# Graph layer with residual and norm: 64-row message ranges in 64x32 tiles, another prologue, and x added by TensorE for all eight tiles

**Profiler page.** The page is one execution under the profiler, slowest core; times in us unless marked ns, Lnnn a source line. Parts: engine busy times, 40 slices in busy tenths (PEclk is TensorE's granted clock), DMA queues, the critical chain, the costliest instruction groups (busy, mean ns, idle before and its releaser), DMA issues.

```text
span 794.5 us, 26828 instructions
## 1 busy us (share of the span) xinstructions
PE 700.5 (88%) x9520; PEld 419.1 (53%) x9520; DVE 712.2 (90%) x2111; ACT 551.6 (69%) x1378; POOL 457.1 (58%) x500
## 2 busy tenths in 40 slices
PE   3378899999999999999999999999999999999962
PEld 3363355555555555555555555555555555555541
DVE  4667689999999999999999999999999999999985
ACT  0312357777777777777777877777777777787787
POOL 2887587655666665666575665665565657652000
PEclk9999999999999999999999999999999999999998
DMA  7242799999999999999899999999999999999894
GB/s 151 76 136 68 203 255 255 298 299 263 295 309 286 271 303 293 288 281 321 263 310 290 275 301 300 276 304 270 302 298 272 322 267 297 290 290 282 261 311 155
DMA packets 178676, 210.29 MB, mean 265 GB/s; under 512 B 19073, under 2 KB 107518, under 8 KB 178435
## 3 DMA queue, kind: packets, MB, share of 16 engines
q1 hardware_dynamic: 151879, 156.89, 66.1%
q0 software_dynamic: 12544, 25.72, 12.9%
q10 hardware_dynamic: 14112, 25.90, 9.0%
HBM read 128.20 MB, written 80.23 MB: 262 GB/s over the span
## 4 chain that ended last, share of the span: by engine, by line
PE 67%; DVE 14%; issue 9%; DMA 5%; ACT 3%; SPq 1%; POOL 0%; POOLq 0%; DVEq 0%; ACTq 0%
PE agg_ps L518 24%; PE mt_ps L554 12%; PE agg_ps L531 10%; PE c_ps L505 9%; DVE prod L633 8%; PE mt_ps L557 7%; PE m_ps L544 5%; DVE both L578 2%; DMA dst_tab<-dst_tail 2%; ACT on L610 2%; PE agg_ps L431 2%; DMA xn<-x 1%; DVE dif L579 1%; SPq L757 1%; DMA msg_scratch<-mrow 1%
## 5 line engine op out<-in xcount | busy, mean ns | idle before, releaser
L469 POOL DMA_INDIRECT xg<-x,src_tab x392 | 431.1, 1100 | 150.3 <-issue 131.4
L610 ACT ACTIVATE on<-ha_y,nmr,rstd 128x128 f32<-128x128 f32 x784 | 322.2, 484 | 105.5 <-DVE nmr L600 105.4
L633 DVE TENSOR_TENSOR prod<-xts,c_ps 128x512 f32<-128x512 f32 x490 | 327.1, 673 | 50.1 <-PE c_ps L505 48.7
L518 PEld LDWEIGHTS agg_ps<-win,mask 112*32 112x32 f32 x6272 | 215.3, 109 | 98.2 <-issue 88.2
L518 PE MATMUL agg_ps<-win,mask 112*32 112x128 f32 x6272 | 245.9, 274 | 0.0
L505 PE MATMUL c_ps<-ht,gsel_sb 128*128 128x512 bf16 x490 | 166.2, 390 | 36.4 <-DVE prod L633 36.3
L570 DVE BATCH_NORM_STATS2 st<-ha_y 128x6 f32<-128x128 f32 x784 | 160.4, 276 | 0.1
L672 DVE TENSOR_TENSOR mask<-iota_f,dloc 112x1024 f32<-112x1024 f32 x98 | 119.3, 1218 | 0.0
L482 POOL TENSOR_TENSOR dloc<-win,node_base 112x8 f32<-112x8 f32 x98 | 21.5, 219 | 164.3 <-DMA win<-msg_scratch 133.7
L531 PE MATMUL agg_ps<-xn,cst_sb 128*128 128x512 f32 x196 | 101.5, 599 | 10.5 <-DMA xn<-x 5.6
L554 PE MATMUL mt_ps<-prod,w_sb 128*32 128x512 f32 x784 | 104.8, 607 | 0.0
(11 more groups left out here) (68 smaller groups left out, 343.9 us busy)
## 6 DMA issues: line engine op xcount, KB each, us to landing
xn<-x SPq DMA_DIRECT2D x97, 512.0 KB
out<-on SPq DMA_DIRECT2D x97, 512.0 KB
win<-msg_scratch SPq DMA_DIRECT2D x392, 112.9 KB
msg_scratch<-mrow ACTq DMA_DIRECT2D x98, 258.0 KB
xg<-x,src_tab POOLq DMA_INDIRECT x392
ht<-harm_scratch SPq DMA_DIRECT2D x49, 60.0 KB
ha_y<-attrT SPq DMA_DIRECT2D x1, 1800.0 KB
harm_scratch<-hp SPq DMA_DIRECT2D x3, 600.0 KB
```

The lines of the kernel that those rows point to most:

```text
L469: pool.indirect_dma_start(out=xg[:, b, t, :], out_offset=None, in_=x[:, :], in_offset=bass.IndirectOffsetOnAxis(ap=src_tab[:, c:c + 1], ax ...
L518: last = nc.tensor.matmul(agg_ps[c * QN:(c + 1) * QN, j, :], mask[0:WE, ho, h * RN + c, col:col + QN], win[0:WE, w, h * RN + c, 0:P], star ...
L610: last = nc.scalar.activation(ot[:, j, :], yt[:, j, :], ACT.Identity, bias=nmr[:, sl, j:j + 1], scale=rstd[:, sl, j:j + 1])
L633: v.tensor_tensor(prod[:, h, c, :], xts[:, h, :], c_ps[c % 3][:, :], ALU.mult).then_inc(s_prod, 1)
```

**Timings so far.**

| | before |
|---|---|
| time, median of 3 runs | 803.45 us (799.27 to 803.82) |
| profiled execution, its own time | 796.28 us |
| span of the profile | 794.5 us |
| TensorE matmul busy | 700.5 us, 88% |
| VectorE busy | 712.2 us, 90% |
| ScalarE busy | 551.6 us, 69% |
| GpSimd busy | 457.1 us, 58% |
| DMA | 210.29 MB in 178676 packets, mean 265 GB/s |
| granted TensorE clock, mean share of full | 0.991 |

**Reference program.**

```python
def _L0_gnn_ref(x, edge_index, edge_attr, w0, w1, w2, w3, w4):
    i, j = (edge_index[0], edge_index[1])
    summand = _tensor_product(x[i], edge_attr, [w0, w1, w2, w3, w4])
    out = jax.ops.segment_sum(summand, j, num_segments=x.shape[0])
    return out / float(np.sqrt(NUM_NEIGHBORS))
edge_index = jnp.stack([src, dst])
x = _layernorm(x + _L0_gnn_ref(x, edge_index, edge_attr_9, ...), axis=-1)
return x
```

**Change tried.** A window covers 64 nodes and 64 message rows, so an octet has 16 windows in place of 8, 1024 rows in place of 896. They lie in two halves of the partitions, and the aggregation runs in 64x32 tiles, with matmuls of the two halves (which write different PSUM banks) taking turns. The mask has 128 x 512 elements in place of 112 x 1024. With RN = 2, a partition holds two consecutive nodes at a time, so x and out move in runs of 2 x 512 bytes in place of 4 x 512. PE_TILES = 8: TensorE adds x to both PSUM banks, ScalarE copies both out, and VectorE's add is gone; in an octet, both signals of the aggregation now come at its end. The store of out is issued by ScalarE's queue instead of SyncE's. In the prologue the histogram is replaced: for each of 17 boundaries of an octet a selection matmul brings the row of dst that holds the boundary, and VectorE and ScalarE count the entries below it; the edge numbers are split in three pieces, the first small, and the later pieces are made between the first slots; the first two slots' parts go straight into their tile.

```diff
 OT = 8
-HT = 2
-RN = 4
+WN = 64
+RN = 2
+HT = OT // RN
+RT = 2
 QN = 32
-WE = 112
+WE = 64
+NR = 128
+NP = OT * P // WN // 2
-PE_TILES = 4
+PE_TILES = 8
-PIECES = (slice(0, 4 * QE), slice(4 * QE, AP_COLS))
+PIECES = (slice(0, QE), slice(QE, 4 * QE), slice(4 * QE, AP_COLS))
-HB = 32
+DK = DP + 1
+NB = 2 * NP + 1
...
+        def harmonics_in(sp, t):
+            k, r, first = t // AR, t % AR, t % WINS
+            need(sp, s_coef, 5 * (t - 3) + 5 if t >= WINS else 0)
+            sp.wait_ge(s_hw, 16 * PARTS * (1 if k < 1 else 2 if k < 4 else 3))
+            sp.dma_start(ht[0:PARTS * COEF, first * QE:(first + 2) * QE].rearrange("j (t c) -> j t c", t=2),
+                         harm_d.rearrange("(j r) c -> j r c", r=AR)[:, r:r + 2,
+                                                                    k * QE:(k + 1) * QE]).then_inc(s_ht[first // 2], 16)
...
+        def rows_pe(pe, pairs):
+            for i in pairs:
+                for odd in (True, False):
...
+                    nc.tensor.matmul(row_ps(odd).rearrange("p j f -> p (j f)")[:, 0:DC + 1],
+                                     sel[0:DK, i if odd else NP + i, :], dhf[0:DK, :], start=True,
+                                     stop=True).then_inc(s_gr, 1)
...
+        def count_dve(dve, pairs):
...
+                v.tensor_scalar(less[0:NO, :], rows[:, 0:DC], cut[0:NO, i:i + 1], 0.0, ALU.is_lt, ALU.add,
+                                accum_out=inrow[0:NO, i:i + 1])
+                v.tensor_copy(full[0:NO, i:i + 1], rows[:, DC:DC + 1]).then_inc(s_cv, 1)
+        def count_act(act, pairs):
...
+                nc.scalar.activation(sign[0:NO, :], rows[:, 0:DC], ACT.Sign, bias=cut[0:NO, c:c + 1], scale=-1.0,
+                                     accum_out=inrow[0:NO, c:c + 1])
+                nc.scalar.copy(full[0:NO, c:c + 1], rows[:, DC:DC + 1]).then_inc(s_ca, 1)
...
-        def histogram_pe(pe, chunks):
-            for ch in chunks:
-                pe.wait_ge(s_oh, ch + 1)
-                for c in range(HCH):
-                    last = nc.tensor.matmul(pro_ps[0:HB, 0:HB], oh[:, ch % 2, 0, :, c], oh[:, ch % 2, 1, :, c],
-                                            start=(ch == 0 and c == 0), stop=(ch == DC // HCH - 1 and c == HCH - 1))
-                last.then_inc(s_hist, 1)
...
             pe.wait_ge(s_mask, o + 1)
-            for j in range(OT):
-                h, col = j // RN, j % RN * QN
-                if j == PE_TILES:
-                    need(pe, s_yv, o)
-                for c in range(RN):
-                    last = nc.tensor.matmul(
-                        agg_ps[c * QN:(c + 1) * QN, j, :], mask[0:WE, ho, h * RN + c, col:col + QN],
-                        win[0:WE, w, h * RN + c, 0:P], start=(j >= PE_TILES),
-                        stop=(j == PE_TILES - 1 or j >= PE_TILES), tile_position=(0, c * QN))
-                if j % RN == RN - 1:
-                    last.then_inc(s_agg, 1)
+            for jj in range(OT // RT):
+                for b in range(RT):
+                    j = b * (OT // RT) + jj
+                    h, r = j // RN, j % RN
+                    if j == PE_TILES:
+                        need(pe, s_yv, o)
+                    for c in range(4):
+                        k = (h * 4 + c) % OT
+                        last = nc.tensor.matmul(
+                            agg_ps[c * QN:(c + 1) * QN, j, :],
+                            mask[b * WN:b * WN + NR // RT, ho, k, r * QN:(r + 1) * QN],
+                            win[b * WN:b * WN + NR // RT, w, k, 0:P], start=(j >= PE_TILES), stop=True,
+                            skip_group_check=(j < PE_TILES), tile_position=(b * WN if RT > 1 else 0, c * QN))
+                    if j % (OT // 2) == OT // 2 - 1:
+                        last.then_inc(s_agg, 1)
 
         def pe_add_x(pe, o):
...
-            nc.tensor.matmul(agg_ps[:, 0:PE_TILES, :], ident, xn[:, xo:xo + PE_TILES, :], start=True, stop=False)
+            for j in range(0, PE_TILES, OT // 2):
+                nc.tensor.matmul(agg_ps[:, j:j + OT // 2, :], ident, xn[:, xo + j:xo + j + OT // 2, :], start=True,
+                                 stop=True, skip_group_check=True)
...
                 need(act, s_norm, o - 3)
-                act.wait_ge(s_agg, 2 * o + 1)
-                nc.scalar.copy(y[:, o % WINS, 0:PE_TILES, :], agg_ps[:, 0:PE_TILES, :]).then_inc(s_y, 1)
+                for j in range(0, PE_TILES, OT // 2):
+                    act.wait_ge(s_agg, 2 * o + 1 + j // (OT // 2))
+                    last = nc.scalar.copy(y[:, o % WINS, j:j + OT // 2, :], agg_ps[:, j:j + OT // 2, :])
+                last.then_inc(s_y, 1)
...
-                for i in range(OT // 2):
-
-                    sp.dma_start(win[0:WE, w, 2 * i:2 * i + 2, :],
+                for i in range(NP):
+                    b, k = 2 * i // OT * WN, 2 * i % OT
+                    sp.dma_start(win[b:b + WE, w, k:k + 2, :],
                                  msg_d[bass.ds(los[i] + (P - WE), 2 * WE), :].rearrange(
                                      "(t p) d -> p t d", p=WE)).then_inc(s_win[w], 16)
```

More of the change, by code:

```diff
@@ L108, in build @@
         hp = [sb(f"hp{i}", [AP_ROWS, AP_COLS], BF16) for i in range(PARTS)]
[L110 to L124, removed]
+        dh = sb("dh", [P, DC + 1], I32)
+        dhf = sb("dhf", [P, DC + 1])
+        prev = sb("prev", [P, 1])
+        edges = sb("edges", [P, NB, NO])
+        upto = sb("upto", [P, NB, NO])
+        sel = sb("sel", [P, NB, NO])
+        cut = sb("cut", [P, NB])
+        less = sb("less", [P, DC])
+        sign = sb("sign", [P, DC])
+        inrow = sb("inrow", [P, NB])
+        full = sb("full", [P, NB])
+        lo_f = sb("lo_f", [P, NB])
+        lo_i = sb("lo_i", [P, NP], I32)
+        bound = sb("bound", [P, 1])
+        bad = sb("bad", [P, DC])
+        bad2 = sb("bad2", [P, 3, NP])
         badc = sb("badc", [P, 2])
         flag = sb("flag", [1, 1], I32)
-        lo_row = sb("lo_row", [1, HB * HB // 2], I32)
+        lo_row = sb("lo_row", [1, NO * NP], I32)
         idx = sb("idx", [P, WINS, QT], I32)
@@ L139, in build @@
         dloc = sb("dloc", [P, 2, OT])
-        mask = sb("mask", [P, 2, OT, P])
+        mask = sb("mask", [P, 2, OT, WN])
         xn = sb("xn", [P, WINS * OT, P])
@@ L158, in build @@
         pro_ps = agg_ps[:, OT - 1, :]
-        s_zero = sem("s_zero")
+        s_dz = sem("s_dz")
+        s_tz = sem("s_tz")
+        s_wz = sem("s_wz")
+        s_hz = sem("s_hz")
+        s_dh = sem("s_dh")
         s_cst = sem("s_cst")
+        s_src = sem("s_src")
+        s_dst = sem("s_dst")
+        s_tail = sem("s_tail")
         s_gsel = sem("s_gsel")
-        s_hz = sem("s_hz")
         s_w = sem("s_w")
-        s_wz = sem("s_wz")
         s_wsc = sem("s_wsc")
[L168 to L172, removed]
+        s_ha = [sem(f"s_ha{i}") for i in range(len(PIECES))]
         s_hc = sem("s_hc")
@@ L176, in build @@
         s_hw = sem("s_hw")
-        s_dh = sem("s_dh")
+        s_iota = sem("s_iota")
+        s_iof = sem("s_iof")
         s_q = sem("s_q")
[L179 to L182, removed]
+        s_sel = sem("s_sel")
+        s_gr = sem("s_gr")
+        s_cv = sem("s_cv")
+        s_ca = sem("s_ca")
+        s_lo = sem("s_lo")
+        s_sort = sem("s_sort")
         s_bad = sem("s_bad")
@@ L253, in prologue_sp @@
[L253 to L263, removed]
+            attr_in(sp, 0)
@@ new lines, in prologue_sp @@
+            sp.wait_ge(s_tz, 1)
+            sp.dma_start(src_tab[0:E_TAIL, full_cols:full_cols + QT], src_tail[:, :]).then_inc(s_tail, 16)
+            sp.dma_start(dst_tab[:, 0:full_cols], dstT[:, :]).then_inc(s_dst, 16)
+            sp.dma_start(dst_tab[0:E_TAIL, full_cols:full_cols + QT], dst_tail[:, :]).then_inc(s_dst, 16)
+            attr_in(sp, 1)
+            attr_in(sp, 2)
+            sp.wait_ge(s_hz, 1)
+            for part in range(PARTS):
+                for t in range(2):
+                    if part < 2:
+                        sp.wait_ge(s_hc, part + 1)
+                    else:
+                        sp.wait_ge(s_hl, 1)
+                    sp.dma_start(ht[part * COEF:(part + 1) * COEF, t * QE:(t + 1) * QE],
+                                 hp[part][t:AP_ROWS:AR, 0:QE]).then_inc(s_ht[0], 16)
@@ L273, in harmonics_sp, with prologue_dma_act, pad_sp @@
                     sp.wait_ge(s_hl, i + 1)
[L274 to L278, removed]
+                sp.dma_start(harm_d[part * AP_ROWS:(part + 1) * AP_ROWS, PIECES[i]],
+                             hp[part][:, PIECES[i]]).then_inc(s_hw, 16)
+        def harmonics_in(sp, t):
[5 more added lines that the diff above has]
+                                                                    k * QE:(k + 1) * QE]).then_inc(s_ht[first // 2], 16)
+        def prologue_dma_act(act):
+            act.wait_ge(s_dz, 1)
+            act.dma_start(dh[0:DP, 1:DC + 1], dst.rearrange("(p c) -> p c", c=DC)).then_inc(s_dh, 16)
+            act.dma_start(dh[1:DK, 0:1], dst.rearrange("(p c) -> p c", c=DC)[:, DC - 1:DC],
```

(189 more changed lines are left out.)

157 lines of the change are left out of this document (70 added, 87 removed).

**Forecast.** The prediction took the DMA engines, 96.1% filled by packets, to decide: 803 us plus 67 us for DMA less 42 us for the prologue gave 828 us, stated as 825 us, range 768 to 850.

**Effect.**

| | before | after |
|---|---|---|
| time, median | 801.95 us (799.27 to 803.82, 4 runs) | 1002.88 us (998.25 to 1004.77, 4 runs) |
| ratio to before | | 1.25, 95% interval 1.244 to 1.2561 |
| span of the profile | 794.5 us | 1001.7 us |
| weight loads of the first and last add of x by TensorE start at | 96.5 and 778.9 us | 89.8 and 986.0 us |
| TensorE, VectorE, ScalarE busy | 88, 90, 69% | 77, 60, 62% |

The account below looks back on a forecast made before the run.

Parts of the forecast that it names:

- DMA decides, +67 us: In the steady slots, smaller and more packets cost 0.89 us a slot, less slack 0.68 us, times 98: +67 us.
- TensorE nearly cancels, -0.2 to +0.3 us a slot: On TensorE, the second add of x costs 0.86 us; 64x32 tiles save up to half of an aggregation of about 2 us.
- The prologue gives 42 us: In the prologue, the 12.86 us histogram chain goes; first add of x at about 54 us, not 96.53: -42 us.
- The other side: Packets cost by bytes, DMA no bound, TensorE's loop stays 7.16 us, prologue gain stands: about 765 us; faster by over 1%: 0.33.

**Why the prediction was wrong.**

The prediction was 825 us with a range of 768 to 850; the kernel took 1002.9 us. The direction came out right by luck: the reason given for it, the DMA engines, was not what made the kernel slower, and the size was wrong.

**The main cause is the time that SyncE needs to issue the window transfers.** SyncE is the engine whose instruction stream issues the loads of windows and of x. The change doubles the window transfers to 8 an octet (1024 nodes, the work of one slot), and an issue of the new form (2 x 64 rows) takes 0.60 us in place of 0.34. With the register work a transfer comes every 0.8 us, and with the load of x, the load of coefficients and the load of window starts SyncE's stream fills the 9.2 us slot; it waited for others 5.7 us between 100 and 900 us, where the kernel before let it wait some 2.2 us in each slot. Cutting the window transfers of the kernel before into eight, with the same bytes and nothing else of the change, took it from 800.5 to 975.5 us. Putting four transfers with the same bytes into the changed kernel took that from 1002.9 to 905.7 us; keeping eight in a form that issues in 0.47 us took it to 916.2 us.

**The step that failed: the sum left out SyncE.** It went through TensorE, VectorE and the DMA engines, and took the doubled transfers only as 128 more rows of packets, 4.6 us of DMA engine time a slot. The profile before held the numbers: issues of 0.34 us that came every 0.53 us with their register work, and 2.2 us of waiting a slot in SyncE's stream. Four more at that price are 4 x 0.53 = 2.1 us, all of its slack. At 0.8 us, eight take 6.4 us where four took 2.1; less the 0.5 us of the store of out, which moved to ScalarE's queue, that is 3.8 us more, 1.6 us beyond the slack, or some 155 us in 98 slots, of the 214 us by which the stretch between the first and the last add of x grew. The other loads of the stream became longer too (the issue of x from 0.49 to 0.67 us in the mean, the load of window starts from 0.85 to 1.04), some 36 us more. That the issue would take 0.60 us could not be read from the window transfers before; that an issue can was visible in the prologue, where nine of the eleven weight loads took 0.58 to 0.64 us.

**DMA decides, +67 us: wrong here.** The prediction took the DMA engines for full and charged the change for smaller and more packets. The packet's price was about right: after the change the queue that stores out and messages spent 24.8 us x 16 / 7358 = 54 ns on packets of 1174 bytes, where a 1 KB packet had been put at 53 ns. But the engines' share fell to 81%, and with x and out moved in 2 KB runs again the kernel still took 998.8 us. The reading that 96% of 16 engines leaves no room failed too: with four window transfers and x added by TensorE for four tiles only, the packets' times added up to 110% and the kernel took 811.5 us. There the same bytes and packets went through in slots of 7.28 us, against 7.04 us before, so the DMA engines force at most 0.24 us a slot, or 24 us. DMA stands in the chain of that kernel (28% between 100 and 700 us), so the term may be real; its size was not measured by itself.

**TensorE nearly cancels, -0.2 to +0.3 us a slot: the times fit, the order was missed.** In the changed kernel with four window transfers the 64 matmul passes of the aggregation took 1.25 us, in place of 1.75 + 0.09 + 0.22 = 2.06 us; the add of x took 1.96 us in place of 0.86. The sum is +0.3 us. The Trainium skill, TensorEngine Tiling (Array Packing), Theoretical Speedup, gives up to twofold for a dimension of at most 64; this case's trace gives 2.06 / 1.25 = 1.65.

What the sum did not see is that ScalarE can now copy the banks only after the end of the aggregation, that the next add of x waits for both copies, and that with ScalarE's other work in program order this makes a loop of 8.4 us. Adding x by TensorE for four tiles again, on top of four window transfers, took the kernel from 905.7 to 811.5 us, so this second cost is worth some 90 us there. It adds nothing visible to the change as timed, since SyncE's stream is longer still; undoing the add alone in the changed kernel was not run.

**The prologue gives 42 us: it gave 6.7.** The 42 us were an estimate without a sum, more than three times the one piece (12.86 us) that it named. The first add of x came at 89.8 us in place of 96.5, not at 54. Three pieces stand in the new chain: the weights' loads, which ScalarE issues until 9.0 us and which land at 24.2 us; the row matmuls, 11.70 us and more, one for each of 17 boundaries; and the third piece of the edge numbers, which ScalarE and VectorE split by turns from 62.4 to 71.5 us (2.87, 3.44 and 2.76 us). Removing a piece of 12.86 us from a chain says what may go, not what comes up next.

**The other side**, 765 us if DMA were no bound and TensorE's loop stayed: DMA was no bound in the change as timed, but SyncE's stream was, and behind it the loop of TensorE and ScalarE.

**What to carry to other kernels.**

Before splitting a transfer, sum up what its issuing engine's stream needs in a slot, issues at their measured price plus register work, and compare it with what that stream waits; only that slack is free. In these runs an issue's price belonged to its form, so take it from a row of the same form or measure it first. When work moves to an engine with time to spare, follow the order too: a copy that can only start at the end of the product and must end before the next one is a loop, whatever the busy shares say.

**What the runs showed of the hardware.**

The issue of a transfer by SyncE took, in the median: 0.34 us for 2 x 112 rows of 516 bytes, 0.45 us for 2 x 48, 0.60 to 0.61 us for 2 x 64 and for 4 x 64, and 0.47 us for 64 runs of 1032 bytes. It goes neither with the bytes nor with the number of runs (2 x 112 rows hold more of both than 2 x 64); why is open. The Trainium skill, DMA: Bandwidth & Descriptors, Anatomy of one DMA — SWDGE (gpsimd) path, calls descriptor generation "small, variable" for GpSimd's path. The window transfers here go by SyncE, where their issues held 42% of the chain; what an issue spends its time on no run here shows.

TensorE's clock fell after gaps in its work. Windows view of the kernel after (window, its length, busy us of each engine, granted clock, DMA share, GB/s):

```profile
60.00:80.00 20.00, 8.78 (x45) 4.03 (x40) 12.56 (x12) 8.33 (x8) 12.34 (x9) 0.72 0.41 114
...
400.00:500.00 100.00, 82.11 (x1033) 37.31 (x1043) 63.90 (x221) 66.48 (x165) 46.55 (x53) 0.95 0.81 231
```

Between 62 and 75 us, while the edge numbers were split, the chain has no TensorE work and TensorE was busy 3.16 us of 13; from 68.7 to 82.4 us the granted clock was half, the 1.2 GHz level. The eight weight passes at 80.36 us took 1.87 us, where at the full 2.4 GHz they took 1.00 us. In the steady part TensorE waits for x: after 2.36 us of idle time it added x at 627.08 us, from 628.5 to 631.9 us the clock was half, and the eight weight passes at 629.50 us took 1.86 us. The mean was 0.92 to 0.97, against 1.00 in the kernel before. The add of x shows both levels (min/median/max ns):

```profile
L576 PE MATMUL agg_ps<-xn,cst_sb x392: 592/592/1222, 90.0 to 986.4; 128*128 128x512 f32 x196
```

So the lower clock came with the waits for SyncE and went with them: with eight window transfers in the form that issues in 0.47 us the granted clock was 1.00 between 400 and 500 us.
